# Three of four stacked products: 12 transfers an item instead of 16 in the attention's queries and keys

**Profile.** The page is one execution under the profiler, slowest core; times in us unless marked ns, Lnnn a source line. Parts: engine busy times, 40 slices in busy tenths (PEclk is TensorE's granted clock), DMA queues, the critical chain, the costliest instruction groups (busy, mean ns, idle before and its releaser), DMA issues.

```text
span 1635.4 us, 27565 instructions
## 1 busy us (share of the span) xinstructions
PE 1438.9 (88%) x9777; PEld 1247.0 (76%) x9777; DVE 1028.3 (63%) x2455; ACT 916.5 (56%) x2160; POOL 717.0 (44%) x710
## 2 busy tenths in 40 slices
PE   7997599999999997589978888879965999999996
PEld 5776599999999985466766666667744999999996
DVE  2998376776677767457766766757654555655552
ACT  5886255555555532267766666667844545554552
POOL 0787443344334114344444455553344444544443
PEclk9989799999999999799988999999976999999998
DMA  5411356555655531586576665566743223433312
GB/s 178 136 56 32 84 162 180 154 163 175 180 158 160 150 110 41 97 142 124 117 129 114 117 127 101 103 119 112 110 129 99 72 53 92 98 88 89 52 22 26
DMA packets 139448, 182.00 MB, mean 111 GB/s; under 512 B 22485, under 2 KB 107296, under 8 KB 139312
## 3 DMA queue, kind: packets, MB, share of 16 engines
q1 hardware_dynamic: 110512, 127.23, 31.3%
q0 software_dynamic: 28160, 51.96, 15.7%
q10 hardware_dynamic: 640, 1.05, 0.4%
HBM read 107.28 MB, written 42.08 MB: 91 GB/s over the span
## 4 chain that ended last, share of the span: by engine, by line
PE 64%; DVE 15%; another core or an unknown queue 8%; issue 6%; ACT 3%; POOL 2%; DMA 1%; SPq 1%; ACTq 0%; DVEq 0%; POOLq 0%
PE banks L942 40%; PE banks L1483 4%; PE banks L1440 4%; PE banks L451 3%; PE banks L1536 2%; PE banks L1004 2%; DVE X L1705 2%; DVE rm L1737 2%; DVE hidden L977 2%; DVE smax L1695 2%; PE banks L1496 1%; PE banks L1457 1%; DVE lo_w L911 1%; PE banks L1498 1%
## 5 line engine op out<-in xcount | busy, mean ns | idle before, releaser
L942 PE MATMUL banks<-hi_x,hi_w 128*128 128x320 f32 (+1 forms) x832 | 291.6, 350 | 36.5 <-DVE hidden L977 29.7
L942 PE MATMUL banks<-lo_x,hi_w 128*128 128x320 f32 (+1 forms) x832 | 286.5, 344 | 0.0
L942 PE MATMUL banks<-hi_x,lo_w 128*128 128x320 f32 (+1 forms) x832 | 286.1, 344 | 0.0
L942 PE MATMUL banks<-hi_w,hi_h 128*128 128x256 f32 x896 | 261.5, 292 | 6.8 <-issue 4.5
L884 POOL DMA_INDIRECT xe<-pooled,idx x160 | 155.7, 973 | 228.2 <-PE banks L1004 183.1
L942 PE MATMUL banks<-lo_w,hi_h 128*128 128x256 f32 x896 | 254.4, 284 | 0.0
L942 PE MATMUL banks<-hi_w,lo_h 128*128 128x256 f32 x896 | 254.2, 284 | 0.0
L942 PEld LDWEIGHTS banks<-hi_x,hi_w 128*128 128x128 f32 x832 | 158.9, 191 | 58.7 <-DVE hidden L977 33.4
L1896 POOL DMA_INDIRECT out<-X,tab x64 | 106.3, 1661 | 200.5 <-DVE X L1999 185.8
L1589 ACT ACTIVATE PN<-banks,smax 128x256 f32<-128x256 f32 (+1 forms) x512 | 180.7, 443 | 13.3 <-DVE smax L1695 13.2
L942 PEld LDWEIGHTS banks<-hi_w,hi_h 128*128 128x128 f32 x896 | 172.3, 192 | 8.4 <-issue 5.9
(11 more groups left out here) (187 smaller groups left out, 3100.7 us busy)
## 6 DMA issues: line engine op xcount, KB each, us to landing
w<-in_L_ffn_w SPq DMA_DIRECT2D x96, 256.0 KB, 5.6
done<-res SPq DMA_DIRECT2D x32, 640.0 KB
QS<-parts_qk SPq DMA_DIRECT2D x128, 128.0 KB
BIG<-in_L_ffn_W SPq DMA_DIRECT2D x16, 1024.0 KB
KS<-parts_qk SPq DMA_DIRECT2D x120, 128.0 KB
mask<-in_c_masks SPq DMA_DIRECT2D x16, 257.0 KB, 2.8
pooled<-XF SPq DMA_DIRECT2D x16, 256.0 KB, 3.2
WS<-in_L_cond_W SPq DMA_DIRECT2D x16, 256.0 KB
```

Of the source, the lines that this page charges most:

```text
L942: last = e.matmul(o, a[i], b[j], start=start and k == 0, stop=stop and k == 2, skip_group_check=True)
```

**Old kernel.**

- time, median of 3 runs (lowest to highest): 1644.0 us (1638.05 to 1645.99)
- the profiled execution's own time: 1637.33 us
- its span: 1635.4 us
- busy TensorE / VectorE / ScalarE / GpSimd, share of the span: 88% / 63% / 56% / 44%
- 700 to 1180 us, most of the attention: TensorE busy: 418.28 of 480.00 us
- there: DMA engines busy, bytes moved: 0.66, 118 GB/s
- there: granted TensorE clock: 0.92
- whole span, instruction queues q8 and q14: 79 and 57 packets, 1.29 and 0.47 MB

**Computes.**

```python
q, k = (rope(q), rope(k))
scores = jnp.einsum('bqhd,bkhd->bhqk', q, k) / math.sqrt(hd)
causal = jnp.tril(jnp.ones((Tt, Tt), dtype=bool))
scores = jnp.where(causal, scores, jnp.asarray(-1000000000.0, scores.dtype))
probs = jax.nn.softmax(scores, axis=-1)
attn = jnp.einsum('bhqk,bkhd->bqhd', probs, v).reshape(Bb, Tt, d) @ Wproj
```

**Change tried.** The fourth part of each head (low half of the queries, low half of the keys) is no longer transferred, so that an item takes six transfers for the queries and six for the keys. In the first two items the queries' fourth part is still transferred once into each buffer, so that the rows hold finite numbers; the keys' fourth part stays at the zeros that were written at the start. The matmuls keep their shape, and the sum that they form lacks the product of the two low halves. The counts that the waits compare with are adjusted.

```diff
-    N_STACK = 16 * HQ * NPART
+    def stacked(x, b):
+        return 16 * HQ * ((NPART - 1) * (b + 1) + (min(b + 1, 2) if x == 0 else 0))
...
         for s in range(HQ):
-            for part in range(NPART):
+            for part in range(NPART if b < 2 and x == 0 else NPART - 1):
                 rows_ = slice(s * P // HQ + part * HD, s * P // HQ + (part + 1) * HD)
...
             for x in range(2):
-                e.wait_ge(s_stack[x], N_STACK * (b + 1))
+                e.wait_ge(s_stack[x], stacked(x, b))
...
                 if b >= 1:
-                    e.wait_ge(s_stack[d[0]], N_STACK * b)
+                    e.wait_ge(s_stack[d[0]], stacked(d[0], b - 1))
```

**Estimate beforehand.** TensorE was taken to set the attention's pace, with an unnamed wait the chain's largest share (15.2% of 480 us). Taking 18 us for 14 query rounds and 1 us for the keys off 1644 gave 1625 us, 1609 to 1641 8 times in 10.

**After the run.** Change in run time: -0.38%.

In 19 runs of each the changed kernel took 1635.1 us (median; 1627.76 to 1642.08) and the kernel before 1640.78 us (1634.89 to 1718.98; the ratio leaves that last, disturbed run out). The ratio is 0.9962, with a 95% interval of 0.9947 to 0.9978: faster by 0.38%, some 6 us, where 19 us were forecast. The profiled execution has a span of 1634.7 us.

A forecast was written before the change was run, and what follows sets the result against it.

The forecast's parts named there:

- faster by over 0.5%: Whole kernel: the outcome class holding the forecast of 1625 us, given a chance of 0.74.
- a wait of VectorE, ahead of the attention's row sums: Attention, after the queries' low half: 5.64 us idle, ending about when the 5.11 us burst of eight query transfers does.
- 14 rounds at 5.1 us: Attention: the wait happened 14 times, 72.0 us in all; shortening it in 14 rounds saves 18 us.
- 1.28 us a round: Query burst: two of eight transfers removed, 0.64 us each, so burst and idleness behind it end 1.28 us earlier.
- 1 us in all: Keys' shorter burst: may take a similar wait off other places; the rows show none, so only 1 us added.
- the engines' instruction loads queue behind the burst: Attention, VectorE's wait: the engines' own instruction loads were held behind the query transfers; 18 us of gain rested on it.
- no wait on the stacks shows: Attention: the profile rows show no wait on the stacks themselves, as the matmuls use them a good deal later.
- a way to an unchanged time: VectorE's wait: if the load is held only by the burst's start, time stays at 1644 us; no separate chance given.
- the class within 0.5%: Whole kernel: the outcome of a time within 0.5% of the kernel before, given a chance of 0.21.

**Why the prediction was wrong.**

The forecast was 1625 us, 19 us off, and faster by over 0.5%; the kernel took 1635.1 us, faster by 0.38%.

What sets the wait. The forecast read a wait of VectorE, ahead of the attention's row sums, as lasting as long as the burst of eight query transfers that begins with it, and took the burst's 5.11 us in one round as the proof of it. This is the step that failed. The wait is made by GpSimd's gathers of the first layer's results, which are issued one after the other in the same place. With all query transfers left out from the third of the 16 items on (the kernel took 1624.03 us), the stretch that holds the wait (from VectorE's low half of the queries to its low half of the keys) still took 10.32 us, on the mean of items 6 to 13, where it took 11.06 before the change and 10.86 after; with the gathers left out (1550.13 us) it took 4.59 us, with 12 transfers an item and with 16 alike. The main cause of the small gain is this: the change shortens a burst that by itself holds nobody, and of the wait's 76.2 us in the twelve items it left 71.3.

The trace of the kernel before had a sign of it. In items 6, 8, 10 and 12 the wait lasted 7.4 to 7.6 us and ended 1.9 to 3.2 us behind the burst; item 8's burst and the end of its wait (start us, us; idle before in brackets):

```profile
919.32 5.08 SPq L1384 DMA_DIRECT2D QS<-parts_qk  x8
...
927.56 0.26 DVE L1747 RECIPROCAL rsum<-banks 128x16 f32<-128x16 f32 x1 [7.58 <-remote]
```

How often it is paid. The forecast counted 14 rounds at 5.1 us, from 14 waits of 72.0 us in all. These lie in 11 rounds: in 11 they stand ahead of the first row sum (4.54 to 7.62 us), and three more, of 0.81 to 1.53 us, stand ahead of the second in the same rounds. With 11 rounds its own sum would give 11 x 1.28 = 14 us in place of 18.

The size per round. From the burst the forecast had 1.28 us a round, all in that stretch. Measured there: 0.20 us. The rest of the round, for which 1 us in all was forecast, gave 1.01 us a round instead. In one trace of each kernel the twelve rounds from item 2 to item 14 got 7.78 us shorter, 4.85 us of it TensorE's busy time at a higher granted clock (0.91 to 0.93) and 2.93 us its idleness. So there is a gain, but in these traces only where gathers and transfers run together: without gathers the same rounds take 325.65 us with 12 transfers and 325.48 with 16. How the gathers turn fewer transfers into these microseconds was not settled; with the queries' transfers cut alone the ratio was 0.9967, with the keys' alone 0.9975, and the two can't be told from each other or from the whole change.

The mechanism behind it. The forecast guessed that the engines' instruction loads queue behind the burst. In the round from which it read this, the wait (814.94 to 820.58 us) has no packet of an instruction queue at all. Its rows of queues (packets, MB, share of 16 engines) are these two, SyncE's transfers and GpSimd's gathers:

```profile
q1 hardware_dynamic: 312, 0.52, 51.9%
q0 software_dynamic: 161, 0.43, 33.8%
```

Of the twelve waits of items 2 to 13 seven have none, and five have one. And without gathers a burst of eight, with the DMA engines busy for 0.72 of the time (0.64 before), holds no one.

That no wait on the stacks shows was right, and held after the change too. The forecast also had a way to an unchanged time, a wait held by the burst's start and not by its length. The time came close to that, and faster by 0.38% is in the class within 0.5%, to which the forecast gave 0.21; but its mechanism fails too, as the stretch stayed at 10.32 us with no burst of queries at all. The last two rounds of the kernel before already had a burst of eight and stretches of 4.40 and 5.17 us, after the gathers had ended. That 1635.1 us lies in the stated range of 1609 to 1641 us is luck: the sum started from a median of 1644.0 us, 3.2 us above that of the 19 runs, and the gain is some 6 us where 19 were forecast.

The Trainium skill, "DMA: Bandwidth & Descriptors", section "SWDGE vs HWDGE vs iDMA", says that DMAs issued from GpSimd have their descriptors worked out by software on GpSimd and written to rings in SBUF, while SyncE's are made by hardware. The runs fit a cost that goes with the issuing and not with the bytes, but don't show the software's part: with gathers of rows an eighth as wide the stretch stayed at 10.75 us, and with none it was 4.59 us.

**What to carry to other kernels.**

Two things that happen at the same place in every round can't be told apart by how well their lengths match; look for a round in the same trace that has only one of them, here the last two, or in which the lengths differ, here a wait of 7.58 us behind a burst of 5.08. A cause that moves packets, as an instruction load does, can be looked for among the packets of the wait itself. A wait whose releaser has no name is priced only once it is known what ends it: before counting transfers that are taken away, ask which other queue is busy there. In a round with many gathers issued from GpSimd, look at these first: here, in single traces, they cost (414.19 - 325.48) / 12 = 7.4 us a round, against 0.65 us for four transfers of 128 KB.

**What the runs showed of the hardware.**

Gathers issued from GpSimd held back ScalarE and VectorE, which use neither their data nor GpSimd at that point: with the gathers left out the stretch there fell from 10.86 to 4.59 us. In the run without query transfers the two took up TensorE's results at steps of 1.43 to 1.47 us; in a round of the kernel before, such starts stand 1.43 and 1.49 us apart (1033.09, 1034.52 and 1036.01 us). Their waits for TensorE were long, while TensorE was let go within 0.1 us of what ScalarE had done: in the run without query transfers a copy of ScalarE ended at 1023.87 us and TensorE's transposes behind it began at 1023.92. Whether TensorE's work or only the news of it came late isn't shown. The Trainium skill, "Perfetto Trace Analysis", section "Tensor Engine Instruction (MATMUL, LD_WEIGHTS)", says that the profiler estimates the end of a matmul and doesn't observe it. So the records here can't tell the two apart.

A lock between GpSimd and VectorE would not do as the whole cause. The Trainium skill, "SBUF — State Buffer", section "SBUF: two separate sides", says that among the engines' ports only the pair that GpSimd and VectorE share causes contention, and that ScalarE never waits there. Here ScalarE waited too, 25.5 us ahead of the values' copy alone in the kernel before (700 to 1180 us, releaser "remote"), and had no such wait, but 1.2 us put down to TensorE, once the gathers were left out.

The granted clock followed: 0.91 in the twelve rounds before, with TensorE idle for 57.0 of 414.2 us, and 1.00 without the gathers, with TensorE idle for 2.7 of 325.5 us. Its busy time for the same matmuls was 322.8 us there instead of 357.2. So of the 88.7 us that the gathers cost in these rounds, 34.4 us are longer matmuls at the lower clock (1.2 in place of 2.4 GHz for part of the time) and 54.3 us idleness.
